# GraphSAGE with residual layer norm: the edge-record step moves to step 0 and refills its index tiles by halves, and ScalarE's column means go ahead of its first-layer squares

## The edit

`records` and `keys` are called in step 0 of a pass instead of step 2. The refill of the four index tiles is taken out of `records` and becomes `rows`, done by halves: columns q = 4 to 7 (used first by GpSimd) at the end of step 0, columns 0 to 3 at the end of step 3. Each half waits only for the scatters and gathers of its own half of the block before, so `r_put` and `indices` become pairs of semaphores. GpSimd's record gathers wait for a step inside `records` instead of for the refilled tiles, and its column transfers wait for the half that they read. On ScalarE the column means and the stores of `own` go ahead of the squares of the first dense layer in the same step.

```diff
-RECORDS = 2
+RECORDS, LATER_ROWS = 0, 3
+HB = CB // 2
@@ GpSimd
             with pool.Fori(0, nb) as i:
-                pool.wait_ge(indices, i + 1)
+                pool.wait_ge(conv_step, 3 * i + 2)
                 gather_records(i + 1)
                 for q in reversed(range(CB)):
+                    if q % HB == HB - 1:
+                        alone_wait(pool, indices[q < HB], i + 1, v["mark"])
                     pool.wait_ge(s["transposed"], CB * i + CB - q)
...
-                                                 bounds_check=N - 1, oob_is_err=False).then_inc(r_put, 16)
+                                                 bounds_check=N - 1, oob_is_err=False).then_inc(r_put[q < HB], 16)
@@ ScalarE
+                for block, j in beside(TURN, k, now, before):
+                    col["mean"](act, block, j)
+                    col["mean"](act, block, j + 1)
+                    store_own(block, j)
                 if k < PAIRS - 1 and not is_tail(i):
                     squares_1(i, k + 1)
                 elif k == PAIRS - 1:
                     squares_1(i + 1, 0)
-                for block, j in beside(TURN, k, now, before):
-                    col["mean"](act, block, j)
-                    col["mean"](act, block, j + 1)
-                    store_own(block, j)
                 delayed(act, i, k, 1, early, lambda: squares_2(i, k, (k + 1) % 2))
@@ VectorE
             def records(i):
                 dve.wait_ge(rec_got, 16 * CB * i + 16 * CB)
-                dve.wait_ge(r_put, 16 * CB * i)
-                dve.wait_ge(s["gathered"][0], 16 * i)
-                dve.wait_ge(s["own"][0], 16 * i)
+                for half in range(2):
+                    dve.wait_ge(indices[half], i)
                 ve.tensor_copy(coming[:, 0, :], got[:, :, SRC])
-                ve.tensor_copy(v["src_i"][:], got[:, :, SRC])
-                ve.tensor_copy(v["dst_i"][:], got[:, :, DST])
+                ve.tensor_copy(coming_dst[:], got[:, :, DST])
...
-                ve.tensor_copy(kept[:, bass.ds(i, 1), :, :].rearrange("p o k c -> p (o k) c"), coming[:])
-                ve.tensor_scalar(v["slot_i"][:], v["slot_i"][:], float(P * CB), None, ALU.add)
-                ve.tensor_copy(v["put_i"][:], coming[:, 1, :]).then_inc(indices, 1)
-                dve.wait_ge(indices, i + 1)
+                ve.tensor_copy(kept[:, bass.ds(i, 1), :, :].rearrange("p o k c -> p (o k) c"), coming[:]).then_inc(kept_made, 1)
+
+            def rows(i, half):
+                lo = HB * (1 - half)
+                part = slice(lo, lo + HB)
+                dve.wait_ge(r_put[half], 16 * HB * i)
+                dve.wait_ge(s["gathered"][lo], 16 * i)
+                dve.wait_ge(s["own"][lo], 16 * i)
+                ve.tensor_copy(v["src_i"][:, part], coming[:, 0, part])
+                ve.tensor_copy(v["dst_i"][:, part], coming_dst[:, part])
+                ve.tensor_scalar(v["slot_i"][:, part], v["slot_i"][:, part], float(P * CB), None, ALU.add)
+                ve.tensor_copy(v["put_i"][:, part], coming[:, 1, part]).then_inc(indices[half], 1)
...
                 if k == RECORDS:
                     records(i + 1)
                     keys(i + 2)
+                    rows(i + 1, 0)
+                if k == LATER_ROWS:
+                    rows(i + 1, 1)
@@ before the first block
                     records(0)
+                    keys(1)
+                    rows(0, 0)
+                    rows(0, 1)
                     next_block(0)
-                    keys(1)
```

More of the change, by code:

```diff
@@ L589, in dense_and_first @@
         sem, ("y_made", "y_stats", "y_aggr", "y_rooted", "y_rstd", "o_made"))
-    ready, e_made, rec_got, cur_made, r_put = map(
-        sem, ("ready", "e_made", "rec_got", "cur_made", "r_put"))
+    ready, e_made, rec_got, cur_made, kept_made = map(
+        sem, ("ready", "e_made", "rec_got", "cur_made", "kept_made"))
+    r_put, indices = sems("r_put", 2), sems("indices", 2)
     own_stored = v["col_sems"]["own_stored"]
     conv_step, key_step, pass_step = sem("conv_step"), sem("key_step"), sem("pass_step")
-    indices = sem("indices")
-    coming = sb("coming", [P, KEPT, CB])
+    coming, coming_dst = sb("coming", [P, KEPT, CB]), sb("coming_dst", [P, CB])
     r_asked, r_found, r_kept = sem("r_asked"), sem("r_found"), sem("r_kept")
@@ L785, in _ @@
                                          bass.IndirectOffsetOnAxis(v["f_get"][:, 0:1], 0)).then_inc(s["own"][q], 16)
-            pool.wait_ge(indices, nb + 1)
-            alone_wait(pool, r_put, 16 * CB * nb, v["mark"])
+            pool.wait_ge(kept_made, nb + 1)
+            for half in range(2):
+                alone_wait(pool, r_put[half], 16 * HB * nb, v["mark"])
             with pool.Fori(0, nb) as i:
@@ L1165, in second_layer @@
                                       for n in range(1, deep)]
-    HB = CB // 2
     x_own = sb("x_own", [P, CB, D])
```

## The computation

```python
def _sage_conv(x, src, dst, Wl, bl, Wr, num_nodes):
    agg = segment_sum(x[src], dst); cnt = segment_sum(ones, dst)
    mean = agg / maximum(cnt, 1)[:, None]
    out = mean @ Wl.T + bl + x @ Wr.T
    return out / maximum(norm(out, axis=-1, keepdims=True), 1e-12)

h = relu(_sage_conv(x, src, dst, W1l, b1l, W1r, n))
h = _sage_conv(h, src, dst, W2l, b2l, W2r, n)
return layernorm(x + h)
```

## Where the time went without the edit

| | before |
|---|---|
| median of 3 runs | 3064.02 (3061.79 to 3064.2) |
| profiled execution: time, span | 3062.59, 3060.5 |
| PE busy | 2782.4 (91%) |
| DVE busy | 2335.0 (76%) |
| ACT busy | 2187.3 (71%) |
| POOL busy | 1583.2 (52%) |
| mean DMA rate over the span | 212 GB/s |

### Profiler output for the unedited kernel

How to read it: one execution, slowest core, us unless ns; L and a number is a source line. 1 busy time by engine, 2 the same in 40 slices (tenths; PEclk the granted TensorE clock), 3 DMA queues, 4 the chain that set the end, 5 groups by cost and what they waited for, 6 DMA issues and landing times. The chain is left out here.

```text
span 3060.5 us, 65886 instructions
## 1 busy us (share of the span) xinstructions
PE 2782.4 (91%) x14271; PEld 2341.8 (77%) x14458; DVE 2335.0 (76%) x9027; ACT 2187.3 (71%) x8065; POOL 1583.2 (52%) x1654
## 2 busy tenths in 40 slices
PE   0999969999998999999999999999999699898896
PEld 0777758888887878888788888888888577777775
DVE  5899957777776767677677677777777689999996
ACT  0777747777776777777777777777777477777775
POOL 1000066766766667667676655454000167777775
PEclk9999989999999999999999999999999799999999
DMA  3566657767676676776676677777777456666663
GB/s 143 195 218 218 222 177 226 236 215 227 215 230 214 219 226 218 225 236 218 217 235 213 216 246 247 243 242 245 247 242 239 170 152 183 190 197 188 193 192 118
DMA packets 309504, 649.79 MB, mean 212 GB/s; under 512 B 63916, under 2 KB 180492, under 8 KB 308825
## 3 DMA queue, kind: packets, MB, share of 16 engines
q1 hardware_dynamic: 211056, 506.86, 48.8%
q0 software_dynamic: 64896, 111.94, 13.6%
q10 hardware_dynamic: 33512, 30.57, 3.0%
HBM read 354.98 MB, written 300.99 MB: 214 GB/s over the span
## 5 line engine op out<-in xcount | busy, mean ns | idle before, releaser
L762 POOL DMA_INDIRECT got<-edge_records,e_idx x232 | 223.3, 962 | 557.0 <-DVE e_idx L989 487.3
L1244 POOL DMA_INDIRECT gathered<-h_all,get_idx x224 | 225.3, 1006 | 364.3 <-DVE get_idx L1413 295.2
L817 PE MATMUL ps_z1b<-w1s_sb,xT_tile 128*128 128x256 f32 x1560 | 374.2, 384 | 4.6 <-issue 1.7
L817 PE MATMUL ps_z1a<-w1s_sb,xT_tile 128*128 128x256 f32 x1568 | 372.0, 381 | 1.6
L817 PE MATMUL ps_z2a<-w2s_sb,hT 128*128 128x256 f32 x1568 | 370.5, 379 | 3.1 <-issue 1.4
L817 PE MATMUL ps_z2b<-w2s_sb,hT 128*128 128x256 f32 x1560 | 368.6, 379 | 3.1 <-ACT hT L911 0.3
L817 PEld LDWEIGHTS ps_z2a<-w2s_sb,hT 128*128 128x128 f32 x1568 | 298.9, 191 | 54.6
L817 PEld LDWEIGHTS ps_z2b<-w2s_sb,hT 128*128 128x128 f32 x1560 | 297.4, 191 | 54.4
L484 PE MATMUL ps_colT<-ident,mean 128*128 128x128 f32 x900 | 185.3, 288 | 164.9 <-ACT mean L476 164.8
L817 PEld LDWEIGHTS ps_z1b<-w1s_sb,xT_tile 128*128 128x128 f32 x1560 | 302.2, 194 | 39.4 <-issue 0.2
L817 PEld LDWEIGHTS ps_z1a<-w1s_sb,xT_tile 128*128 128x128 f32 x1568 | 299.6, 191 | 37.6
(11 more groups left out here) (175 smaller groups left out, 6949.4 us busy)
## 6 DMA issues: line engine op xcount, KB each, us to landing
xT_tile<-xT SPq DMA_DIRECT2D x195, 512.0 KB, 5.2
x_tile<-x SPq DMA_DIRECT2D x195, 512.0 KB, 5.8
h_all<-h_tile SPq DMA_DIRECT2D x195, 512.0 KB, 5.8
out<-o_tile SPq DMA_DIRECT2D x195, 512.0 KB
self_x<-own ACTq DMA_DIRECT2D x225, 128.0 KB
h_all<-col_out SPq DMA_DIRECT2D x225, 128.0 KB
own<-h_all SPq DMA_DIRECT2D x225, 128.0 KB
x_own<-self_x SPq DMA_DIRECT2D x225, 128.0 KB
```

The costliest lines, as they stand in the source:

```text
L762: nc.gpsimd.indirect_dma_start(got[:, q, :], None, v["recs"], bass.IndirectOffsetOnAxis(v["e_idx"][:, q:q + 1], 0)).then_inc(rec_got, 16)
L817: last = te.matmul(z[:, r, :], aT[:, r, h, :], w[:, h, :], start=False, stop=(r == 1 and h == H - 1))
L1244: nc.gpsimd.indirect_dma_start(b["gathered"][:, q, 0:D], None, table, bass.IndirectOffsetOnAxis(get_idx[j // HB][:, q % HB:q % HB + 1], 0) ...
```

## Timing with the edit

Change in run time: -2.7%.

The kernel takes 2981.94 us (2979.2 to 2984.32, 4 runs) against 3063.83 us before, a ratio of 0.9734 with a 95% interval of 0.9717 to 0.9751: 82 us faster, outside the predicted range.

What follows compares the result with a forecast made beforehand. TensorE was taken to bound the stretch beside the sweep, about 400 to 1740 us. Gains of 50 us from waits for means and 4 us from the clock, less 5 us for step 0, gave 3064 - 49 = 3015 us, range 2990 to 3046.

Steps and rivals of the forecast that it cites:

- the stretch: Where block columns run beside the sweep, about 400 to 1740 us, some 1340 us in which the change was to act.
- the waits that would go: TensorE's for ScalarE's column means, 79.0 us in 58, and VectorE's before the records, 61.4 us in 22 blocks.
- TensorE bounds that stretch: At about 400 to 1740 us TensorE, busy 284.78 of 300 us, sets the time; 5%, about 68 us, is idle.
- GpSimd would no longer wait for VectorE: Beside the sweep, GpSimd was to run further ahead, off the path; no size in us was given.
- three quarters as gone, 50 us: Of TensorE's waits for column means, 79.0 - 12.3 = 67 us, 50 us vanish; the rest returns through later squares and norm.
- The small terms: Over 1340 us, a third of the clock's missing 13 us returns, 4 us; some 5 us are deducted for step 0.
- the heavier step 0: Step 0 of each pass, which takes in the record work of about 2.5 us; some 5 us deducted in all.
- the two parts would each bring their share: Beside the sweep, moved records nearly end VectorE's 61.4 us wait; earlier means, by 1.0 us, cover most remaining short waits.
- The way to the other side that the prediction named: Late squares delay VectorE's sums four times a block; TensorE loses 1 us net per block over 28, 3092 us; slower 0.06.

## Review

### Why the prediction was wrong

The prediction was 3015 us, a gain of 49 us; the gain was 82 us. It had the direction, the stretch and the waits that would go. It failed in the picture of the bound, and so in the size.

**The main cause of the measured outcome** is that a ring through GpSimd held the passes, and the change cut it: records, keys and the next record gathers no longer wait for the last scatter, since the refill of the index tiles now stands behind the record step and is done by halves. A ring is a closed circle of waits: GpSimd's next record gathers waited for VectorE's keys, the keys followed the record step, the record step waited for the landing of GpSimd's last scatter, and that scatter stood at the end of GpSimd's 32 issues. Before, a lap was 41.1 us of 32 issues on GpSimd, 3.1 us on average from the end of the last scatter's issue to the records, and 3.0 us for records, keys and the wake-up of GpSimd. These make 47.2 us; the passes measured 47.1 us on average, and TensorE's uninterrupted pass is 44.1 us. The number that shows it: two added gathers a pass made the kernel before 114 us slower (3175.31 us) and the changed kernel only 4 us (2986.08 us, intervals overlapping). And taking 6.9 us a pass of matmuls out of the kernel before did not speed it up but left it 45 us slower, 3111.3 us in a single execution. How much of the cut is due to moving the refill behind the record step, and how much to the halves, no run parts. The Trainium skill, "DMA: Bandwidth & Descriptors", section "Anatomy of one DMA — SWDGE (gpsimd) path", puts a fixed cost of about 2.0 us on a transfer issued by GpSimd, which it lays mostly to the write receipt. This case's landings do not agree with a constant: with the means alone moved in the kernel before, the time from the end of the last scatter's issue to the records was 2.40 us in one pass and 6.27 us in another.

**The step "TensorE bounds that stretch" failed.** It was read from a busy share of 95%, 284.78 of 300 us. A ring that runs a little longer than the busiest engine's work leaves exactly such a share. The trace of before had the sign: GpSimd waited for the record indices in 27 of 28 passes, 166.5 us, and for nothing else that was long, and VectorE waited for GpSimd's last scatter in 22. Two engines that each wait for the other once a pass can close a ring. The prediction said that GpSimd would no longer wait for VectorE, which came true, but put GpSimd off the path, where before it was the path.

**The term of the sum that failed is "three quarters as gone, 50 us".** Of 67 us of TensorE's waits for ScalarE's means, a quarter was to come back because the squares of the first dense layer now follow the means. The waits for means went from 79.0 to 9.7 us, so 69.3 us went, all but the start's. Nothing came back from the squares: TensorE had no gap from the fourth pass on, with ScalarE busy 234.14 and VectorE 229.56 of 300 us.

**The small terms were mis-sized.** For the clock 4 us were counted and 5 us deducted for the heavier step 0, together 1 us of loss. Up to the second layer 81.9 - 69.3 = 12.6 us were gained beside those waits. Up to there TensorE's idle time of every kind fell by 74.7 us (from 194.4 to 119.7), so some 5 us of the 12.6 are other idle time and some 7 us are time in which TensorE was busy. The granted clock rose from 0.98 to 0.99 in 380 to 1740 and from 0.99 to 1.00 in 1000 to 1300. No run sizes the clock's part by itself. In the steady passes the record work in step 0 costs nothing: TensorE has no gap in them. At the start it costs: with the records back in step 2 and the tiles still split the kernel took 2970.77 us, 11 us less, of which 9 us lie in the second and third pass, where the changed kernel's refills waited for scatters.

**That the two parts would each bring their share was half right.** The changes to the records and the index tiles, with ScalarE's order left as it was before, gave 44 us (3021.94 us), for 1.4 us a pass. The means' new place alone, in the kernel before, made it 46 us slower (3112.52 us). Together they gave 82 us. Put on top of the record part, the same move of the means, which takes the stores of `own` along, is worth about 40 us, 1.6 us a pass (45.7 to 44.1 us), of which TensorE's two waits for means are 0.46 + 0.70 us. While the ring was closed, the time that it freed on TensorE only went into a longer wait at the ring's closing point.

**The way to the other side that the prediction named,** late squares that hold up VectorE's sums, did not show. The change of order did make a kernel slower, but only alone, and there the pass grew by 1.6 us while the time from the last scatter's issue to the records grew from 3.12 to 4.65 us on average. Why that landing grew stays open.

### What to carry to other kernels

A busy share of 95% does not prove a bound. Before summing stalls, follow the longest wait of every engine, the transfer-issuing one too, and see whether the waits close a circle; if they do, add up the lap and compare it with the pass. An engine's idle time inside the ring is not slack: two issues of 1.25 us each cost 114 us though the engine idled 6 us a pass.

Where a tile is refilled once a pass behind the last of its readers, do not let the work that starts the next fetches wait for that refill, and refill in parts, each behind its own readers. The two together cut the ring here, wherever the record step stood (2981.94 us in step 0, 2970.77 us in step 2). Do the small reorderings of an engine after the ring is cut, and judge them there, since the same reordering measured 46 us slower before and about 40 us faster after.

### What the runs showed of the hardware that was not expected

The time from the issue's end of a 128-row scatter of 4 bytes a row to its landing, as the record step saw it, ran from 2.4 to 6.8 us within one kernel (the kernel before with the means alone moved). It goes with two 512 KB transfers of the sweep, the load of `xT_tile` and the store of `h_tile`. Over the last 27 record steps of each of the four kernels in which the ring was closed, the time was 2.2 to 3.1 us where SyncE issued both 0.9 us or more after the end of the scatter's issue, and 4.5 to 7.1 us where it issued both 0.3 to 2.8 us ahead of it. That they cause it was not tried. The kernel with 6.9 us a pass less of matmul work, 45 us slower, had 5.07 us on average instead of 3.12 us. The Trainium skill, "DMA: Bandwidth & Descriptors", section "Latency and other measured facts", gives HBM access 0.2 us on average and 2 us at high load. Landings that are longer beside large transfers fit that direction; no run here measured HBM access or the load by itself.
